# A local transformer whose attention values take another road between two SBUF layouts

## The edit

The weights' value columns are put in another order on the host: all even heads' columns first, then all odd heads'. So the two projection pieces of values are the two parities, and `v_sb` becomes two buffers of [128 tokens, 2 parities, 512]. The DRAM tensor and its store are gone. `move_values(m)` copies straight from the two `v_sb` buffers (this tile's and the last tile's, whose last 32 tokens the first window needs) into `v_t[m % 2]`, in ten transfers: for each parity two of 32 rows and three of 64 rows, each row 2 KB in one run. A semaphore `v_moved` counts them. ScalarE's `read_values(m, ...)` now waits for the moves of tile `m - 1`, `mix(m)` for those of tile `m`. All five lists `body(n)` are written in another order, with other offsets of tiles; `LANDS` goes from 5 to 9, which adds rounds in which no call has a tile.

```diff
-LANDS = 5
+LANDS = 9
...
+        W.v_sb = [sb(f"v_sb{b}", [P, 2, HP * LD]) for b in range(2)]
...
-        pool.memset(W.v_t[0][0:WIN, 0:2], 0.0).then_inc(W.zeros_set, 1)
+        pool.memset(W.v_sb[1][:, :, :], 0.0).then_inc(W.zeros_set, 1)
...
-        VLOADS = 16 * 2 * NW
+        MOVES = 16 * 2 * (NW + 1)
...
-            def load_values(m):
+            def move_values(m):
                 if not on(m):
                     return
-                r0 = tile(m)[2]
-                sp.wait_ge(v_stored, 16 * (m + 1))
+                sp.wait_ge(v_read, 2 * (m + 1))
                 sp.wait_ge(pv_ready, max(m - 1, 0))
+                now, last = v_sb[m % 2], v_sb[(m + 1) % 2]
                 for c in range(2):
-                    for w in range(NW):
-                        src = v_dram[r0 + w * WIN:r0 + (w + 2) * WIN, :].rearrange("k (h c d) -> k h c d", c=2, d=LD)
-                        sp.dma_start(v_t[m % 2][c * LD:(c + 1) * LD, w], src[:, :, c, :]).then_inc(v_loaded, 16)
-
-            def store_values(m):
-                if not on(m):
-                    return
-                l, s, c0 = tile(m)
-                sp.wait_ge(v_loaded, VLOADS * max(m - NT + 2, 0))
-                sp.wait_ge(v_read, 2 * (m + 1))
-                sp.dma_start(v_dram[WIN + c0:WIN + c0 + P, :], v_sb[:, :]).then_inc(v_stored, 16)
+                    r0 = c * LD
+                    to = (lambda r, rows, w: v_t[m % 2][r:r + rows, w].rearrange("p h n -> p (h n)"))
+                    sp.dma_start(to(r0, WIN, 0), last[P - WIN:P, c]).then_inc(v_moved, 16)
+                    sp.dma_start(to(r0 + WIN, WIN, 0), now[0:WIN, c]).then_inc(v_moved, 16)
+                    for w in range(1, NW):
+                        sp.dma_start(to(r0, 2 * WIN, w), now[(w - 1) * WIN:(w + 1) * WIN, c]).then_inc(v_moved, 16)
...
             def body(n):
-                load_values(n)
-                store_values(n + 1)
+                move_values(n - 1)
                 load_next(n + 1)
...
-                pe.wait_ge(v_loaded, VLOADS * (m + 1))
+                pe.wait_ge(v_moved, MOVES * (m + 1))
...
-                    act.wait_ge(v_stored, 16 * m)
-                    act.activation(v_sb[:, (c - 4) * CH:(c - 3) * CH], pP[c % 2][:, :], ACT.Copy).then_inc(v_read, 1)
+                    act.wait_ge(v_moved, MOVES * m)
+                    act.activation(v_sb[m % 2][:, c - 4], pP[c % 2][:, :], ACT.Copy).then_inc(v_read, 1)
...
-                low_weights(n - 1)
+                low_weights(n + 1)
...
-    a["l_wqkv"] = f["L0_ffn_Wqkv"]
+    w = f["L0_ffn_Wqkv"]
+    v = w[:, :, 2 * INNER:].reshape(DEPTH, P, HP, 2, LD).transpose(0, 1, 3, 2, 4).reshape(DEPTH, P, INNER)
+    a["l_wqkv"] = np.concatenate([w[:, :, 0:2 * INNER], v], 2)
```

More of the change, by code:

```diff
@@ L1106, in local_layers @@
         ex_t = sb("ex_t", [P, HP, P])
-        v_sb = sb("v_sb", [P, INNER])
         z_n = sb("z_n", [P, LH, LD])
@@ L1402, in body @@
                 turn_weights(n - 1, 1)
-                hidden(pair(n - 4), 0)
+                mean(pair(n - 3))
                 project(n + 1, 3)
-                mean(pair(n - 3))
+                hidden(pair(n - 4), 1)
                 turn_queries(n, 0)
@@ L1408, in body @@
                 mix(n - 1)
+                turn_keys(n, 0)
+                turn_keys(n, 1)
+                project(n + 1, 4)
+                variance(pair(n - 3))
+                hidden(pair(n - 4), 2)
             steps(body)
@@ L1530, in body @@
             def body(n):
+                read_values(n - 1, 5)
+                copy_mixed(n - 3, 1)
+                offset(pair(n - 5))
+                square(n, 0)
+                square(n, 1)
+                split_high(n + 1)
+                exponentials(n - 2)
+                table(pair(n - 5), "gelu_and_others")
+                gates(pair(n - 5), 0)
+                square(n, 2)
+                keep_window(n - 1)
+                copy_weights(n - 2, 0)
+                copy_weights(n - 2, 1)
+                square(n, 3)
+                squares(pair(n - 4))
+                copy_queries(n - 1, 0)
                 copy_queries(n - 1, 1)
-                squares(pair(n - 4))
                 gates(pair(n - 5), 1)
```

79 lines of the change are left out of this document (28 added, 51 removed).

## The program it belongs to

```python
for i in range(DEPTH):                                            # 6 layers
    x = attn_layer(shift_tokens(x), Wqkv[i], q_scale[i], k_scale[i], Wo[i]) + x
    x = ffn_layer(shift_tokens(x), ln_g[i], ln_b[i], W1[i], b1[i], W2[i], b2[i]) + x

def attn_layer(...):
    q, k, v = split(x @ Wqkv)                # 128 -> 3 x 1024: 16 heads of 64
    q, k = l2norm(q) * qs, l2norm(k) * ks    # then rotary, with a scale by position
    # windows of 32 tokens; each sees itself and the window before it: 64 keys
    attn = softmax(mask(q k^T * 8)); out = attn @ v
    return out @ Wo
```

## Where the time went without the edit

| | us |
|---|---|
| median of 3 runs | 1486.02 |
| lowest and highest | 1475.47 and 1532.70 |
| the profiled execution | 1466.75 |
| span of its slowest core (core 2) | 1464.9 |
| spans of all cores | 1439.9 to 1464.9 |

### One profiled run, no edit

One profiled execution on the slowest core, in us unless ns is written; L12 is line 12 of the kernel. 1 busy time (PEld: TensorE's weight loads), 2 busy tenths in 40 slices (PEclk: granted clock), 3 DMA queues, 4 the chain that ended last, 5 costly groups with the idle time before them and its releaser, 6 DMA issues. The chain is left out here.

```text
span 1464.9 us, 44399 instructions; the slowest of 8 cores (1439.9 to 1464.9 us)
## 1 busy us (share of the span) xinstructions
PE 1266.3 (86%) x18357; PEld 904.3 (62%) x18357; DVE 997.2 (68%) x1456; ACT 826.9 (56%) x1608; POOL 691.2 (47%) x767
## 2 busy tenths in 40 slices
PE   7899999867898999799889998999889886889844
PEld 6433433236777888677777776877678774445422
DVE  3878775057775878788777886888678863465235
ACT  3466666435664667566666665666566663235522
POOL 2324430037664567567656775667566650500011
PEclk9599999569887889899999998999899997689855
DMA  2000000043444345724572547344743440000000
GB/s 58 1 1 1 1 1 1 0 136 95 112 105 101 67 103 119 138 68 109 104 147 68 108 107 144 68 103 105 143 97 88 89 89 1 22 1 1 1 0 8
DMA packets 222216, 99.26 MB, mean 68 GB/s; under 512 B 206480, under 2 KB 208400, under 8 KB 221888
## 3 DMA queue, kind: packets, MB, share of 16 engines
q1 hardware_dynamic: 221392, 95.63, 29.8%
q0 software_dynamic: 192, 0.59, 0.1%
q10 hardware_dynamic: 432, 0.20, 0.1%
HBM read 70.82 MB, written 25.56 MB: 66 GB/s over the span
## 5 line engine op out<-in xcount | busy, mean ns | idle before, releaser
L306 ACT ACTIVATE att_PT<-att_pS 128x512 f32<-128x512 f32 (+3 forms) x384 | 187.1, 542 | 162.1 <-PE att_pS L254 86.9
L339 DVE TENSOR_REDUCE att_neg_wide<-att_pM 128x1 f32<-128x1024 f32 (+3 forms) x192 | 203.5, 1087 | 75.7 <-PE att_pM L195 38.3
L1605 POOL TENSOR_TENSOR lw_cos_p<-lw_cos_p,lt_rn 128x1024 f32<-128x1024 f32 x96 | 180.7, 1903 | 6.9
L1244 PE MATMUL lt_pP<-lw_w_hi,lt_x_hi 128*128 128x512 f32 x288 | 143.8, 499 | 11.9 <-POOL lt_x_lo L1620 8.8
L1689 DVE TENSOR_TENSOR lw_cos_p<-lt_pP,lt_tab 128x512 f32<-128x512 f32 x192 | 131.9, 687 | 24.4 <-ACT lt_sq L1418 22.0
L1581 POOL TENSOR_TENSOR lw_cos_p<-lw_cos_p,lw_sin_p 128x512 f32<-128x512 f32 x96 | 122.3, 1274 | 36.9 <-DVE lw_sin_p L1689 35.9
L1620 POOL TENSOR_TENSOR lt_x_lo<-lt_XA,lt_x_hi 128x128 fp32r<-128x128 f32 x48 | 22.0, 459 | 236.7 <-ACT lt_x_hi L1497 236.7
L1689 DVE TENSOR_TENSOR lw_sin_p<-lt_pP,lt_tab 128x512 f32<-128x512 f32 x192 | 130.8, 681 | 0.0
L1317 PE MATMUL lt_pS<-lw_v_t,lt_ex_t 64*32 64x64 f32 x6144 | 79.7, 236 | 58.8 <-issue 57.7
L1245 PE MATMUL lt_pP<-lw_w_lo,lt_x_hi 128*128 128x512 f32 x288 | 119.2, 414 | 6.0 <-issue 6.0
L1418 ACT ACTIVATE lt_sq<-lt_pP 128x512 f32<-128x512 f32 x192 | 110.0, 602 | 22.6 <-PE lt_pP L1246 17.0
(11 more groups left out here) (306 smaller groups left out, 2755.0 us busy)
## 6 DMA issues: line engine op xcount, KB each, us to landing
lw_v_t<-lt_v SPq DMA_DIRECT2D x384, 128.0 KB
lt_v<-lt_v_sb SPq DMA_DIRECT2D x48, 512.0 KB, 4.2
lw_stage<-l_wqkv SPq DMA_DIRECT2D x30, 256.0 KB, 3.3
lw_w_o<-l_wo SPq DMA_DIRECT2D x6, 512.0 KB, 5.2
lw_w<-l_w SPq DMA_DIRECT2D x6, 341.0 KB, 4.9
lw_w<-l_w SPq DMA_DIRECT2D x6, 192.0 KB, 6.4
lw_cos_p<-l_wqkv SPq DMA_DIRECT2D x4, 256.0 KB, 4.2
lw_rotary<-c_rotary SPq DMA_DIRECT2D x1, 1024.0 KB, 11.9
```

Of the source, the lines that this page charges most:

```text
L306: act.activation(A.PT[:, GRP * (i % 2) + h, c0:CH], A.pS[s % 3][:, c0:CH], ACT.Exp).then_inc(A.exps, 1)
L339: dve.tensor_reduce(heads[:, n % 2, qt, j, STACK:STACK + 1], A.pM[at % 2][:, :, :].rearrange("p k n -> p (k n)")[:, 0:width], AX.X, ALU.ma ...
L1244: pe.matmul(pP[c % 2][:, :], x_hi[m % 2][:, :], w_hi[b][:, cols], start=True, stop=False)
L1605: pool.tensor_tensor(cp, cp, bcast_last(rn[:, side], LD), ALU.mult).then_inc(scaled[side], 1)
```

## Forecast, written ahead of the run

TensorE was taken as the bound, with 91.5 us idle and a low clock to win back. 25.9 + 31 + 9 - 3 = 63 us off 1466.75 gave 1404, plus 11 a median of 1415 us, range 1378 to 1458.

## Measured

The changed kernel takes 1403.93 us (median of 4 runs, 1401.76 to 1406.33), the kernel before, run beside it, 1508.84 (median of 4, 1475.47 to 1532.7): **a ratio of 0.95, 95% interval 0.9445 to 0.9555**. The median of before holds runs in which one die was granted a lower clock; the ratio leaves those out. The predicted median was 1415, the range 1378 to 1458. The profiled execution took 1406.33 us.

The account below looks back on a forecast made before the run.

Parts of the forecast that it names:

- The bound and the mechanism: Local transformer's rounds: TensorE bounds; its idle time comes from late values at the mix's gate and late instruction blocks.
- The 11 us added for the median: Whole kernel: added to the forecast profiled execution of 1404 us, giving a median of 1415 us.
- Value transfers and where they stand: Ahead of the mix: moves begin right after the value read, so waits there go; 25.9 us, bounds 0 and 25.9.
- Instruction blocks: Mix and score: blocks no longer queue behind values; 37 pauses remain at 0.94 us; gain 31 us, bounds 0 and 65.6.
- The rival that the prediction drew from the rule: Pauses inside the mix: not ends of blocks, would not answer to lighter DMA; no size or separate chance given.
- Clock: TensorE in the rounds: half of the 18 us lost to a low clock comes back; 9 us, bounds 0 and 18.
- Order: Rounds: reordered lists add no busy time, but mix and score follow blocks faster; 3 us charged, bounds 0 and 48.
- Only the gate opens: Rival: pauses inside mix and score stay at 65.6 us, from the rate of instructions alone; median 1451 us; chance 0.15.
- The clock takes it: Rival: denser TensorE is granted 0.8 for longer, some 45 us more over half the rounds; median 1460 us; chance 0.12.
- VectorE holds it: Rival: VectorE's new list makes TensorE wait 1 us each round, 48 us lost; median 1463 us; chance 0.09.
- Slower: the moves come too late for ScalarE: Rival: ScalarE's value read waits for moves; beyond 14.5 us each microsecond costs 48, at 17 median 1535; chance 0.06.

Follow-up runs that it names:

- the piece later: The kernel before, with SyncE asking for each weight piece one round later: 1515.32 us, ratio 1.0248.
- the new order on the old road: The changed kernel's lists on all compute engines, with values stored to DRAM and loaded in eight 256-byte-run loads: 1503.55 us, no ratio given.
- the four corners: The changed kernel's lists with values SBUF to SBUF (2 KB rows 1403.93 us, 256 bytes 1407.8) or through DRAM (2 KB 1428.69, 256 bytes 1503.55).
- the traffic that no one waits for: Changed kernel moving only tile 0's values, plus per tile an unread 512 KB DRAM store and eight 128 KB loads: 1440.41 us, ratio 0.982.
- the kernel of 1418.31 us: The changed kernel's SBUF-to-SBUF moves with the old order on all compute engines and the weight piece asked one round later: 1418.31 us, ratio 0.9573.

## Afterwards

### Why the prediction was right, and where it was not

**The bound and the mechanism** held. TensorE bounded before and after, its idle time had the two named causes, no new wait took the place of the old, and VectorE and ScalarE held nothing up. The sum said -63 us and a profiled execution of 1404; -60.5 and 1406.33 came. That agreement is in part luck: two of its terms missed by 21 and 25 us in opposite directions, and the rounds gave 70.5 us, of which 10.0 were lost outside them. The 11 us added for the median did not come; it lies 2.4 below the profiled execution.

**Value transfers and where they stand: 25.9 us.** Measured 25.9, of which 0.93 was a wait for ScalarE ahead of the last mix and none of the values'. The term was right, but not for the reason given alone. Opening the gate gains only if the traffic does not go to the blocks: with the piece later, or with the new order on the old road, the 25 us were taken back inside the mix or by the clock. The price of the moves was too low, 6.3 us of issue where the text had 3.4 (0.60 us for one of 128 KB, against 0.34 for the weight piece), and with rows of 2 KB in both it is not the row length that sets it. It cost nothing.

**Instruction blocks: 31 us.** This term was mis-sized; it measured 10. The step that failed is "I let all 37 remain at that size", 0.94 us, the size of a score pause. 19 pauses inside the mix remained at 1.36 us. They would not go below 1.31 without any value traffic. The traces show why score was the wrong row. TensorE goes on 2.4 to 2.5 us after the transfer of instructions began, in mix and score alike, but that transfer begins 1.2 us ahead of the last instruction before a score pause and only 0.8 ahead of one in the mix. What starts it earlier or later is open. In the mix on the old road in the new lists the two parts are 2.8 us and 0.2 to 0.4: the values' traffic delays both the beginning and the end of such a transfer.

**The Trainium skill's rule** (Runtime: NRT & Kernel Launch, Instruction fetch mechanics), that crossing a block is mostly hidden, agrees with the trace by number: 47 rounds hold 47 x 2048 / 3 / 256 = 125 ends of blocks, and core 0 shows 44 pauses at such places. It is mostly the ends that fall in mix and score that show. By cost they are not hidden, 25.9 + 19.3 = 45 us on that core. The rival that the prediction drew from the rule, pauses that are no ends of blocks and do not answer to lighter DMA, failed on both counts: they stand at multiples of 256, and inside the mix they fell from 36.0 to 28.0 us by the mean of the cores.

**Clock: 9 us, bounds 0 and 18.** This was the larger miss: 34 us on these two cores, and 23 without the stretch at 0.81, which the changed kernel's execution did not have. The step that failed is the division by a count of matmuls: 48.6 against 49.7 ns compares stretches with different mixtures of short and long matmuls. The same row had the answer, the granted clock 0.93. Busy time times clock was 15.2 to 15.8 us a round on each core looked at, in before, after and the four corners, so the bound should have been 7% of 803.5, 56 us. On the cores of before without a stretch at 0.81 the loss is smaller: core 0 had 16.13 us busy a round against 15.8, some 15 us. Apart from that stretch the clock is not a cause beside the others: the pauses and the falls of the clock went together, in the change and with the traffic that no one waits for, and by the mean of all cores taking away 39 us of idle time gave 65. That the pauses themselves lower the clock is likely but was not tried by itself.

**Order: 3 us.** The new lists against the old ones, on the new road and with the piece later, are within what could be measured (0.95 and 0.9573, intervals that overlap).

**Only the gate opens** (1451 us) did not come, though its mechanism, the rate of instructions, is real: the score's pauses did not fall, 17.8 and 19.3 us, and most of what is left inside the mix is its floor. **The clock takes it** went the other way: denser work was granted more, not less. **VectorE holds it** did not come: TensorE's waits for it are 7.9 us on core 0, and were 6.2 on core 2 of before.

**Slower: the moves come too late for ScalarE.** It did not come here, but the experiments met it. In the changed kernel ScalarE waited once, for 0.2 us; with the old lists and the piece in its old place it waited 297.5 us in 26 waits, and the kernel took 1670. The price in the prediction, that what comes late is lost in full, was the right one: (22.65 - 17.00) x 47 = 266 us against the kernel of 1418.31. But it fell on 26 rounds, about as many as have a weight piece, and not on every one. The cause was a queue, the piece ahead of the moves, and not slow small transfers. The Trainium skill's 2 us fixed for a transfer (DMA: Bandwidth & Descriptors, Anatomy of one DMA), which that section fits to transfers issued by GpSimd, would by an estimate have made the ten over 20 us one after the other; SyncE issued them in 6.3, and their reader came 7.4 us later and did not wait.

### What to carry to other kernels

Where the same DMA engines bring data and instructions, a transfer costs twice: by who waits for it and by the blocks it delays. Removing the wait alone moves the cost; making the traffic smaller, or taking it off the way through DRAM, removes it. Price a low clock by the granted clock of the stretch, never by the mean time of one matmul over different mixtures, and count it in whenever a change takes pauses away. When a read of one engine is made to wait for a transfer, look at what stands ahead of that transfer on its queue: the same road and the same lists gave 1418 us and 1670 by the round in which one weight piece is asked for.
